# A conditioned transformer block on one core: early score blocks, direct part stacks, and a last attention and MLP of their own form

## The edit

The parts of q and k are always laid out as high, middle, low, and made for the heads of the first half (q, then k) and then for the second. Each part goes straight from its tile into its slots of the stack, one transfer for each slot (16 partitions for 8 heads); the scratch tensor in HBM is gone. Batch 1 is loaded into a tile of its own near the start. In steps -2 to 0 score blocks stand ahead of the places where VectorE waits; for batches 0 to 2 ScalarE also makes the high half of z, and for batches 1 and 2 it makes a second copy of q and k, from which GpSimd subtracts; the split of the value and output weights goes from VectorE to ScalarE and GpSimd, and the second MLP matrix's low part is made behind batch 1's parts. Products without use are added: idle ones of 128x128, and each score block of the stretches that stand alone is made a second time, into bank 2. In the last attention VectorE takes the outputs out of PSUM and modulates batch 6, the first two up products of batch 6 are strewn between the steps, and the denominators and the norm of y run in two halves. In the last two MLPs the up products use four banks and a lead of four, and the last output leaves in two halves.

```diff
+PART_SLOTS = (((0, 3, 5), (1, 4), (2,)), ((2, 4, 5), (1, 3), (0,)))
 MROW = NSLOT * DH
 KROWS = MROW + 2
 G = 4
 NG = NH // G
 STEPS = NG * TT
 EPS = 1e-5
+ORDER = (0, 2, 1, 3)
...
+EARLY_FIRST, EARLY_TURN, EARLY_MID, EARLY_QK, EARLY_V = 2, (4, 0), 3, (0, 2, 0, 2), (1, 1, 1, 1)
...
+MAX_FIRST = max_banks(((6, 7, 0, 1), HALF + 2), ((6, 7, 5), EXTRA - 2), *attention(OLD_BLOCKS))
+MAX_SECOND = max_banks(*attention(NEW_BLOCKS), ((6, 7, 0, 1), NH * TT - sum(NEW_BLOCKS)))
...
+IDLE_START, IDLE_ATTENTION = (10, 2, 3, 6), (2, 4)
+WO_AT, TURN_AT = 2, 6
+LAST_TURN_AT, LAST_UP_AT = 4, 7
+LAST_NORM_AT = 5
+LAST_UP_BANKS, LAST_LEAD = (6, 7, 0, 1), 4
...
+        def qk_blocks(i):
+            return QK_BLOCKS if later(i, 0, 1) else EARLY_QK
+        def mid_blocks(i):
+            return 0 if later(i, 0, 1) else EARLY_MID
+        def v_blocks(i):
+            return V_BLOCKS if later(i, 0, 1) else EARLY_V
...
+        def relieved(n, b):
+            return n == 0 and (at(b, 0) or at(b, 1) or at(b, 2)) or n == 1 and final(b)
+        def spared(b):
+            return at(b, 1) or at(b, 2)
+        def up_banks(b):
+            return LAST_UP_BANKS if isinstance(b, int) and b >= NB - 2 else (4, 5)
...
+            sp.dma_start(x1[:], x[1].rearrange("(t p) f -> p t f", p=P)).then_inc(xb_loaded, 16)
...
+                def last_outputs():
+                    for g in range(NG):
+                        k = g // 2
+                        sp.wait_ge(y_evac, NG * i + g + 1)
+                        sp.dma_start(last_den[64 * (g % 2):64 * (g % 2) + 64, k, :], last_ysb[DH::2 * DH, g, :]).then_inc(last_den_loaded[k], 16)
+                        sp.dma_start(y_scr[G * g:G * (g + 1)].rearrange("h r s -> (h r) s"), last_ysb[:, g, :]).then_inc(y_written[g % 2], 16)
+                        if g % 2 == 0:
+                            continue
+                        sp.wait_ge(rec_done, i + k + 1)
+                        sp.dma_start(r_scr[8 * k:8 * k + 8].rearrange("h (a s) -> (h a) s", s=32), last_rec[:, k, :]).then_inc(r_written, 16)
+                        for n in range(2):
+                            sp.wait_ge(y_written[n], 32 * i + 16 * k + 16)
+                        sp.dma_start(last_yc[:, k, :], y_scr[8 * k:8 * k + 8, 0:DH, :]).then_inc(last_loaded[k], 16)
+                        sp.wait_ge(r_written, 16 * (i + k) + 16)
+                        sp.dma_start(last_rb[:, k, :], r_scr[8 * k:8 * k + 8].unsqueeze(1).broadcast_to([8, DH, S])).then_inc(last_loaded[k], 16)
+                if final(i):
+                    last_outputs()
...
+                def fill_stack(b, n, which=(0, 1, 2)):
+                    j = ORDER[n]
+                    w, m = divmod(j, KC)
+                    stack = (qst, kst)[w][par]
+                    for part in which:
+                        sp.wait_ge((part_h, part_m, part_l)[part], 4 * b + n + 1)
+                        for slot in PART_SLOTS[w][part]:
+                            sp.dma_start(stack[slot:MROW:NSLOT, 8 * m:8 * m + 8, :], parts[:, j, part, :]).then_inc(stack_loaded[m], 16)
                 if early(i) and later(i, 2, 1):
-                    for m in range(KC):
-                        sp.wait_ge(stack_loaded[m], 32)
-                if runs(i, 2):
-                    write_parts(i + 2, 0)
-                    write_parts(i + 2, 1)
-                if runs(i, 0):
+                    sp.wait_ge(c6_written, 16)
+                    sp.wait_ge(mod_turned, 2)
+                    sp.wait_ge(bias_turned, 1)
+                    sp.wait_ge(w_split, 2)
+                    sp.wait_ge(vo_split, 2)
+                if early(i) and later(i, 2, 1):
+                    fill_stack(1, 0)
+                    fill_stack(1, 2)
+                    sp.wait_ge(low_split, 4)
+                    sp.wait_ge(krows_set, 1)
+                    sp.dma_start(kst[1][MROW:KROWS, :, :], kst[0][MROW:KROWS, :, :]).then_inc(krows_copied, 16)
+                    fill_stack(1, 1)
+                    sp.wait_ge(half_rows, 2)
+                    load_maxima(qst[1 - par], 0, NH // 2, half_loaded)
+                    fill_stack(1, 3)
+                elif runs(i, 2):
+                    fill_stack(i + 2, 0)
+                    fill_stack(i + 2, 1)
...
+                if final(i - 1):
+                    for n in range(2):
+                        rows = out[i - 1].rearrange("(t p) f -> p t f", p=P)
+                        sp.wait_ge(o_done, i + n)
+                        sp.dma_start(rows[:, 2 * n:2 * n + 2, :], osb[:, 2 * n:2 * n + 2, :]).then_inc(out_written, 16)
...
+            def value_weights():
+                w = slice(2, 4)
+                pool.wait_ge(vo_split, 1)
+                pool.tensor_tensor(wqkvo[1][:, w].rearrange("p n c f -> p (n c f)"), stage[:, 0, 1024:2048],
+                                   wqkvo[0][:, w].rearrange("p n c f -> p (n c f)").bitcast(F32), ALU.subtract).then_inc(vo_split, 1)
...
+                    for n, j in enumerate(ORDER):
+                        if n == 2 and runs(i, -1):
                             z_lo(1, i - 1)
-                        pool.wait_ge(part_m, 4 * b + j + 1)
-                        pool.wait_ge(rest_done, 4 * b + j + 1)
-                        pool.tensor_tensor(parts[:, j, PART_AT[j // 2][2], :], rest[:, j % 2, :], parts[:, j, 1, :], ALU.subtract).then_inc(part_l, 1)
+                        pool.wait_ge(rest_done, 4 * b + n + 1)
+                        if spared(b):
+                            pool.tensor_tensor(rest[:, n % 2, :], rest[:, n % 2, :], parts[:, j, 0, :], ALU.subtract).then_inc(rest_set, 1)
+                            pool.wait_ge(rest_set, 4 * (b - 1) + n + 1)
+                        pool.wait_ge(part_m, 4 * b + n + 1)
+                        pool.tensor_tensor(parts[:, j, 2, :], rest[:, n % 2, :], parts[:, j, 1, :], ALU.subtract).then_inc(part_l, 1)
                     if early(i) and later(i, 2, 1):
-                        mlp_weights()
-                    elif early(i):
+                        mlp_weights(1)
                         pool.wait_ge(c6_done, 2)
-                        pool.memset(vaug[0][:, :, :, DH:], 1.0).then_inc(const_set, 1)
+                        for n in range(2):
+                            pool.memset(vaug[n][:, :, :, DH:], 1.0).then_inc(ones_set, 1)
...
+                for out, done in (((zh_of(n, b), zh_done[n]),) if relieved(n, b) else ()) + ((z_of(n, b), z_done[n]),):
+                    for k in range(KC):
+                        act.activation(out[:, k, :], ps[:, banks + k, :], ACT.Identity, bias=mod[:, 2 * shift + k, bass.ds(b, 1)],
+                                       scale=mod[:, 2 * scale + k, bass.ds(b, 1)]).then_inc(done, 1)
...
+                        act.activation(parts[:, j, 0, :], ps[:, QK_BANKS[n], :], ACT.Identity,
                                        bias=bqk[:, j // 2, j % 2:j % 2 + 1]).then_inc(part_h, 1)
+                        if spared(b):
+                            act.wait_ge(part_l, 4 * b + n - 1)
+                            act.activation(rest[:, n % 2, :], ps[:, QK_BANKS[n], :], ACT.Identity,
+                                           bias=bqk[:, j // 2, j % 2:j % 2 + 1]).then_inc(rest_done, 1)
+                        if at(b, 0) and n % 2:
+                            act.wait_ge(wmlp_loaded[n // 2], 16)
+                            act.activation(w_mlp_high[n // 2], mlp_stage[:, 2048 * (n // 2):2048 * (n // 2 + 1)], ACT.Copy).then_inc(mlp_split, 1)
...
+            def idle(products, bank):
+                for _ in range(products):
+                    pe.matmul(ps[:, bank, 0:P], ident[:], ident[:], start=True, stop=True)
...
+                    if copy is not None:
+                        whole(ps[:, copy, :], qst[1 - par][0:MROW, h, t * P:(t + 1) * P], kst[1 - par][0:MROW, h, :])
...
+                        if final(i) and s == LAST_TURN_AT:
+                            transposes(1, i - 1, up_banks(i - 1)[0])
+                        if final(i) and s >= LAST_UP_AT:
+                            up(divmod(s - LAST_UP_AT, 3 * KC)[0], (divmod(s - LAST_UP_AT, 3 * KC)[1],))
...
+                if early(i) and has_b:
+                    pe.wait_ge(mod_turned, 2)
+                    scores(i, par, EARLY_FIRST)
...
+                    for m in range(2):
+                        for w in range(2):
+                            if m == 0 and has_c:
+                                pe.wait_ge(y_evac, NG * (i + 1) + w - 1)
+                                spare_free(4 + w)
                             for k in range(KC):
-                                if w == 0 and m == 0:
+                                if m == 0 and w == 0:
                                     pe.wait_ge(zh_done[0], 2 * b + k + 1)
                                 for n in range(2):
-                                    pe.matmul(ps[:, QK_BANKS[2 * w + m], :], wqkvo[n][:, w, k, m * P:(m + 1) * P], zh[0][:, k, :],
```

(107 more changed lines are left out.)

360 lines of the change are left out of this document (188 added, 172 removed).

## The program it belongs to

```python
c6 = jax.nn.silu(c) @ Wc + bc
sh_msa, sc_msa, g_msa, sh_mlp, sc_mlp, g_mlp = jnp.split(c6, 6, axis=-1)
xm = _modulate(_ln(x), sh_msa, sc_msa)            # x: (8, 512, 256), NH = DH = 16
q = (xm @ Wq + bq).reshape(B, S, NH, DH)
k = (xm @ Wk + bk).reshape(B, S, NH, DH)
v = (xm @ Wv + bv).reshape(B, S, NH, DH)
w = jax.nn.softmax(jnp.einsum('bqhc,bkhc->bhqk', q / DH, k), axis=-1)
y = jnp.einsum('bhqk,bkhc->bqhc', w, v).reshape(B, S, H)
x = x + g_msa[:, None, :] * (y @ Wo + bo)
xm2 = _modulate(_ln(x), sh_mlp, sc_mlp)
h = jax.nn.gelu(xm2 @ W1 + b1, approximate=False)  # MLP = 1024
x = x + g_mlp[:, None, :] * (h @ W2 + b2)
```

## Where the time went without the edit

| | |
|---|---|
| time, median of 3 runs | 735.15 us (734.41 to 738.68) |
| the profiled execution's own time | 736.59 us |
| its span | 734.8 us |
| TensorE busy | 684.5 us, 93% |
| VectorE busy | 553.6 us, 75% |
| ScalarE busy | 390.6 us, 53% |
| GpSimd busy | 233.3 us, 32% |
| moved by DMA | 88.67 MB |
| chain that ended last | TensorE 75%, VectorE 12%, DMA 4%, ScalarE 3% |

### Profiler output for the unedited kernel

How to read it: one execution, slowest core, us unless ns; L and a number is a source line. 1 busy time by engine, 2 the same in 40 slices (tenths; PEclk the granted TensorE clock), 3 DMA queues, 4 the chain that set the end, 5 groups by cost and what they waited for, 6 DMA issues and landing times.

```text
span 734.8 us, 15491 instructions
## 1 busy us (share of the span) xinstructions
PE 684.5 (93%) x6409; PEld 415.3 (57%) x6409; DVE 553.6 (75%) x1012; ACT 390.6 (53%) x463; POOL 233.3 (32%) x169
## 2 busy tenths in 40 slices
PE   4788999869999999999999999999999989998986
PEld 2551333424478635874488447864587437724876
DVE  4769789868986898779887898689877985612553
ACT  5420457308862686348752885268634872497121
POOL 1446002201344132630363134413262123331344
PEclk8875699959999999999999999999999999999998
DMA  9589200591049301952177304930294111021010
GB/s 300 183 244 294 67 17 31 200 249 59 31 149 263 112 31 65 284 144 64 40 241 166 117 30 163 248 112 31 79 282 108 69 34 58 31 74 62 30 37 29
DMA packets 59858, 88.67 MB, mean 121 GB/s; under 512 B 6246, under 2 KB 47740, under 8 KB 56716
## 3 DMA queue, kind: packets, MB, share of 16 engines
q1 hardware_dynamic: 59788, 87.69, 39.5%
HBM read 49.35 MB, written 38.06 MB: 119 GB/s over the span
## 4 chain that ended last, share of the span: by engine, by line
PE 75%; DVE 12%; DMA 4%; ACT 3%; issue 3%; SPq 2%; POOL 1%; ACTq 0%; DVEq 0%
PE ps L649 22%; PE ps L702 13%; PE ps L604 13%; PE ps L854 7%; DVE mx L1007 6%; PE ps L655 6%; PE ps L785 4%; PE ps L858 3%; ACT prob L550 2%; PE ps L641 2%; PE ps L790 2%; PE ps L820 1%; DMA qst<-mrow 1%; DMA xa<-in_x_dram 1%; PE ps L830 1%
## 5 line engine op out<-in xcount | busy, mean ns | idle before, releaser
L1007 DVE TENSOR_REDUCE mx<-ps 128x1 f32<-128x512 f32 x512 | 330.7, 684 | 52.7 <-PE ps L655 30.8
L550 ACT ACTIVATE prob<-ps 128x1024 f32<-128x1024 f32 x256 | 248.2, 1024 | 129.9 <-PE ps L655 75.9
L649 PE MATMUL ps<-qst,kst 98*32 98x512 bf16 x1920 | 146.2, 383 | 1.8 <-ACT prob L550 1.8
L702 PE MATMUL ps<-prob,vaug 128*32 128x512 f32 x1024 | 135.7, 601 | 1.2 <-ACT prob L550 0.6
L649 PE MATMUL ps<-kst,qst 96*32 96x512 bf16 x1336 | 130.7, 389 | 1.4 <-DVE mx L1007 0.6
L489 POOL TENSOR_TENSOR hl<-z,hh 128x512 fp32r<-128x512 f32 x64 | 82.3, 1287 | 130.3 <-DVE hh L1140 130.3
L591 ACT ACTIVATE z<-ps,bias_t 128x512 f32<-128x512 f32 x64 | 44.0, 687 | 126.1 <-PE ps L858 119.4
L649 PEld LDWEIGHTS ps<-qst,kst 98*32 98x32 bf16 x1920 | 54.5, 98 | 77.1 <-issue 28.4
L655 PE MATMUL ps<-kst,qst 96*128 96x512 bf16 x178 | 72.6, 444 | 9.6 <-DVE mx L1007 9.5
L649 PEld LDWEIGHTS ps<-kst,qst 96*32 96x32 bf16 x1336 | 37.7, 95 | 73.0 <-DVE mx L1007 40.0
L604 PE MATMUL ps<-w_hi,hh 128*128 128x256 f32 x256 | 74.6, 292 | 0.3 <-POOL hl L489 0.2
(11 more groups left out here) (110 smaller groups left out, 908.8 us busy)
## 6 DMA issues: line engine op xcount, KB each, us to landing
parts_scratch<-prob SPq DMA_DIRECT2D x32, 384.0 KB, 3.0
qst<-parts_scratch SPq DMA_DIRECT2D x16, 768.0 KB, 9.4
kst<-parts_scratch SPq DMA_DIRECT2D x16, 768.0 KB, 14.3
parts_scratch<-prob SPq DMA_DIRECT2D x32, 256.0 KB, 3.1
y_scratch<-rb SPq DMA_DIRECT2D x32, 256.0 KB, 2.0
xa<-in_x_dram SPq DMA_DIRECT2D x8, 512.0 KB, 4.9
parts_scratch<-prob SPq DMA_DIRECT2D x32, 128.0 KB, 2.9
xd<-in_x_dram SPq DMA_DIRECT2D x8, 512.0 KB, 3.9
```

The costliest lines, as they stand in the source:

```text
L550: act.activation(prob[:, s % 2, 2 * p:2 * p + 2, :], ps[:, 2 * p:2 * p + 2, :], ACT.Exp, scale=1.0 / DH).then_inc(exp_done, 1)
L649: m = pe.matmul(out[32 * n:32 * n + 32, :], weights[:, 32 * n:32 * n + 32], moving, start=True, stop=True, skip_group_check=True)
L702: m = pe.matmul(ps[32 * q:32 * q + 32, 4 + g % 2, :], vaug[par][:, kt, G * g + q, :], prob[:, s % 2, q, :], start=kt == 0, stop=kt == TT - ...
L1007: dve.tensor_reduce(mx[:, t, h:h + 1], ps[:, banks[n], :], AXX, ALU.max).then_inc(max_done, 1)
```

## Timing with the edit

The edit saved 3.4% of the run time.

The changed kernel took 711.26 us (median of 4 runs, 710.67 to 712.55) where the kernel before took 735.73 in the same comparison. The ratio is 0.9664, with a 95% interval of 0.9631 to 0.9698. Ratios in this document are to the kernel before, run beside each variant; spans and milestones are each of one profiled execution, and the spans of the changed kernel's four runs lie between 708.9 and 710.8 us.

A forecast was written before the change was run, and what follows sets the result against it. TensorE was taken to bound the middle, so only the front, the stretch before the second attention and the end could move: 735 - 10 - 2 - 7 - 7 = 709 us. Predicted 709.5 us, 8 times in 10 between 699 and 722.

The forecast's parts named there:

- The middle cannot move: From 180 to 650 us TensorE is busy 464 of 470 us at full clock, so no gain there.
- The front: Up to the first attention: less VectorE work, and 17 of 34 maxima put into its waits (4 us); 10 us gained.
- Repeated and idle products keep the clock up: At the start of attention, products without use should hold TensorE's clock up; 2 us gained.
- Before the second attention: Less VectorE work and a shorter tail of blocks, 4 us; maxima's transfer of 6.66 us brought near 3; together 7 us.
- The end: Products partly cover y and r round trips, denominators and norm run by halves, last output leaves by halves; 7 us gained.
- The strongest way to the other side: Late stack fills hold early blocks and each attention's first exponential: 2 us a batch, no gains elsewhere, about 751 us.

## Afterwards

### Why the prediction was right

The forecast was 709.5 us with a range from 699 to 722; the kernel took 711.26 us, and its ratio to the kernel before is 0.9664. The main cause of the gain is a faster fill of the pipeline. Of the 24.8 us between the two spans, 12.2 are won before the first exponential, and they hang on a chain of links: batch 1 is loaded early, score blocks stand early in VectorE's waits, and the parts of q and k go straight from tile to tile into the stacks, so that the first stack half has landed at 29.4 us and the early blocks can use it. With the early blocks alone taken out the ratio was 0.981. With the stacks filled by way of HBM again it was 1.0006, and with both taken out 1.0014. The direct fill's share is an upper bound, since those runs make 24 writes for each batch where the kernel before made 12: the maxima's rows ahead of the second attention landed 2.9 us later than in the kernel before, counted from the first attention's last exponential. And the end doesn't hang on this chain, as it kept its gain of 6.2 us with the stacks filled by way of HBM.

The total came out better than its terms. In the front the two shares were nearly the other way round, a second lever was not priced, one term was named for the wrong reason, and another was near twice too large; that these nearly cancel in the sum is luck.

- *The middle cannot move.* Right. With the DMA share down from 0.39 to 0.29 a steady batch takes 79.3 us as before; with the HBM way put back it still took 79.3 to 79.8. TensorE is busy 454 of 460 us.
- *The front, 10 us: some 6 from less work on VectorE, 4 from score blocks put into its waits.* Measured 12.2 (first exponential from 76.5 to 64.3 us). The place was right, a run of 34 maxima on a saturated VectorE, and so were the two levers. Their sizes were not. The early blocks taken out cost 6.3 us ahead of the first exponential (10.2 in the span), and ScalarE's and GpSimd's help undone cost 2.0 (4.3 in the span). The forecast put no price on loading batch 1 early: loaded late, the first exponential comes at 71.4, 7.1 us later. And it saw the direct fill only as emptier queues and as a risk, that the fills land late and hold the early blocks. It is what lets them pay: by way of HBM the first half lands at 36.05 us, TensorE's in-order queue holds batch 1's transposes behind the waiting blocks, the maxima's rows wait 9.56 us behind the loads, and the first exponential is back at 76.6. These losses can't be added to one another (25 us, 10, 8 and 4 are more than the 24.8 gained): each piece is a link of the same chain, and breaking one wastes the others.
- *Repeated and idle products keep the clock up at the start of attention, 2 us.* The first attention did become 3.6 us shorter (from its first to its last exponential, 46.6 us after 50.2), and its mean granted clock rose from 0.88 to 0.94. But this did not come from those products: without them the attention took 46.0 us at a clock of 0.95. They did raise the clock from 0.69 to 0.92 between 40 and 64 us, where VectorE bounds the stretch. For the whole kernel their worth is open: the span without them was 0.5 us longer, the median 2.2, within the intervals. The shorter attention goes along with the clock, since without the early blocks, or without VectorE's relief, it took 48.0 and 48.1 us at 0.89; what raised the clock there was not isolated.
- *Before the second attention, 7 us.* Measured 3.9, and this is the term that was mis-sized. Its parts came: from the first attention's last exponential to batch 1's last maximum the time fell from 28.6 to 24.5 us, which is the 4 us named, and from the issue of the maxima's rows to their use it fell from 7.3 to 3.9. But the change also moved the 16 output products, 2.69 us, from inside that wait to behind it. TensorE then stands idle in the wait, and the four products behind it ran at a clock of 0.51 and took 1.84 us, where they took 1.04 at 1.00. Together this gave the 3.4 us back. The forecast had not read that reordering. With the old order the stretch behind the last maximum took 10.4 us instead of 11.9, and the denominators' transfers, not the maxima's rows, were its last wait.
- *The end, 7 us.* Measured 6.2. The up products strewn into the last attention have no part in it: without them strewn, the stretch took 91.7 us against 92.2, because one costs 0.43 us between the steps of attention and 0.24 us in a row, and a step then takes 2.27 us on TensorE where it was bound by ScalarE's two exponentials of 1.02. What is left is the round trip of the outputs and denominators covered by MLP products, four banks in the last two MLPs, and the halved last output (its tail behind the last product is 5.4 us after 5.8). They were read from the trace and not tried one by one, so which of them gives the 6.2 us is not shown.
- *The strongest way to the other side, late stack fills that hold the first exponential.* It is in the trace, but small: the last fill lands at 64.2 us and the exponential follows. Issued from ScalarE instead, the exponential came 1.4 us sooner, held then by the maxima's own transfer, and the attention ended only 0.2 us sooner. Of the other attentions none was held, as the steady batches show.

### What to carry to other kernels

Work put into another engine's waits is worth only as much as its data are early: ask first when the early piece's input lands, and remember that a piece that waits in an in-order queue holds all that stands behind it. A transfer that no steady stretch waits for can still be the first link of a start-up chain, so price it where the pipeline fills and not by its share of the span. And when a diff reorders two items around a wait, read which of them ran inside that wait before. When you undo a route to price it, undo the number of its transfers too, or the run prices your edit along with the route.

### What the runs showed of the hardware

SyncE took 0.60 us to issue each stack fill (128 KB in pieces of 1 KB, landing 2.4 us later as the median in the front), but 0.32 us for a load of one whole stack half from HBM; with 24 fills a batch that is 14 us of its time. Small transfers wait behind large ones: the maxima's rows before the first attention (two transfers of 8 KB) took 3.35 us close behind twelve fill transfers of 128 KB and 9.56 us behind the HBM loads of 768 KB. A matrix product of 128x512 in fp32r took 0.43 us between products that use 32 columns of the array each, and 0.24 us in a row of its own kind, at the full clock in both cases. After 3.67 us without work, four products of 128x512 in bf16 ran at a granted clock of 0.51 and took 1.84 us; 1.33 us behind other products they ran at 1.00 and took 1.04.
